# A two-layer graph attention kernel: projections behind the context, their low halves one step later

### What is the reference?

```python
x = node_fts
mask = rel_edges == 0
for k in range(L):
    q = jnp.einsum('bnd,fd->bnf', x, Wq[k]) + bq[k]
    kk = jnp.einsum('bnd,fd->bnf', x, Wk[k]) + bk[k]
    scores = jnp.einsum('bof,bif->boi', q, kk) / SCALE
    scores = jnp.where(mask, -1e10, scores)
    attn = softmax(scores, axis=2)
    attn = jnp.where(mask, 0.0, attn)
    ctx = jnp.einsum('boi,bid->bod', attn, x)
    ctx = jnp.einsum('bnd,ed->bne', ctx, Wc[k])
    x = layer_norm(x + ctx, ln_g[k], ln_b[k])
```

### What does the change do?

In TensorE's step the projections move from ahead of the context to behind it. In ScalarE's step their high parts move from ahead of the fp16 half to behind it. In VectorE's step the low parts of the step's projections are no longer made in the same step, but in the next one, right behind its masked maximum (those of the very first step stay where they were). The queue that issues the transposing DMA waits, for the first pair's first two tiles, until the projections that read the same buffers are made.

```diff
@@ sync, transpose(p, v)
                 sp.wait_ge(lows16_made, p * STEPS + (v + 1))
+                if p == 0 and v < L:
+
+                    sp.wait_ge(proj_made, FIRST_GROUPS)
                 if v >= RING:
@@ scalar, step(p, last, g)
                                          accum_out=row_sum[:, r:r + 1]).then_inc(probs_made, 1)
-                projections(p, groups_of(last, g))
                 if exists(p, last, g):
...
                     nc.scalar.activation(halves16[g % 2][:, 0, :], probs_ps[:, :], ACT.Identity,
                                          scale=UP).then_inc(highs16_made, 1)
+                projections(p, groups_of(last, g))
+
@@ vector, step(p, last, g)
                                                    accum_out=neg_max[:, r:r + 1]).then_inc(masked, 1)
+
+                if g == TILES and p > 0:
+                    projections(p - 1, groups_of(False, STEPS + TILES - 1))
+                elif g > 1 or p > 0:
+                    projections(p, groups_of(last, g - 1))
                 if exists(p, last, v):
...
                     graph_scale(graph)
-                projections(p, groups_of(last, g))
+                if p == 0 and g == 0:
+                    projections(p, groups_of(last, g))
                 if exists(p, last, g):
@@ tensor, step(p, last, g)
                     done.then_inc(scores_made, 1)
-                for group in groups_of(last, g):
-                    projection(p, last, *group)
                 u = g - LAG
...
                     done.then_inc(ctx_made, 1)
+                for group in groups_of(last, g):
+                    projection(p, last, *group)
```

### What did one profiled run look like?

One profiled execution on the slowest core, in us unless ns is written; L12 is line 12 of the kernel. 1 busy time (PEld: TensorE's weight loads), 2 busy tenths in 40 slices (PEclk: granted clock), 3 DMA queues, 4 the chain that ended last, 5 costly groups with the idle time before them and its releaser, 6 DMA issues.

```text
span 771.2 us, 14766 instructions
## 1 busy us (share of the span) xinstructions
PE 737.5 (96%) x5278; PEld 634.5 (82%) x5278; DVE 666.2 (86%) x1500; ACT 386.2 (50%) x582; POOL 463.7 (60%) x780
## 2 busy tenths in 40 slices
PE   8589999999999999999999999999999999999994
PEld 7467888887888888888888888888788888888873
DVE  6599889988999888998899988998899988888775
ACT  3255554544554545554455555454445454554541
POOL 5638666555666665655565665655565656565676
PEclk9799999999999999999999999999999999999999
DMA  8595895546997679453999588554699854546664
GB/s 305 163 246 112 173 189 131 110 98 158 226 237 166 133 192 190 84 109 88 234 222 226 111 174 185 134 109 99 148 233 237 165 106 86 105 89 103 130 137 96
DMA packets 295817, 120.31 MB, mean 156 GB/s; under 512 B 270016, under 2 KB 287424, under 8 KB 295744
## 3 DMA queue, kind: packets, MB, share of 16 engines
q1 hardware_dynamic: 295520, 118.84, 72.1%
q0 software_dynamic: 224, 0.53, 0.2%
HBM read 43.52 MB, written 8.39 MB: 67 GB/s over the span
## 4 chain that ended last, share of the span: by engine, by line
PE 71%; DVE 10%; issue 6%; ACT 5%; DMA 4%; SPq 2%; POOL 2%; DVEq 0%; ACTq 0%
PE proj_ps L721 18%; PE ctx_ps L821 11%; PE ctx_ps L823 11%; PE ctx_ps L822 11%; PE scores_ps L800 6%; PE scores_ps L801 6%; PE scores_ps L803 6%; DVE masked_scores L611 3%; DMA spread<-peaks 3%; PE proj_ps L763 3%; ACT halves L505 2%; DVE halves L675 2%; DMA landing<-halves 2%; ACT probs_ps L495 1%; SPq L331 1%
## 5 line engine op out<-in xcount | busy, mean ns | idle before, releaser
L495 ACT ACTIVATE probs_ps<-masked_scores,neg_max 128x1024 f32<-128x1024 f32 x128 | 143.1, 1118 | 339.1 <-DVE neg_max L611 339.1
L821 PE MATMUL ctx_ps<-z,landing 128*128 128x256 f16 x1024 | 279.8, 273 | 3.2 <-DVE y L633 1.8
L822 PE MATMUL ctx_ps<-z,landing 128*128 128x256 f16 x1024 | 279.1, 273 | 0.0
L823 PE MATMUL ctx_ps<-z,landing 128*128 128x256 f16 x1024 | 279.1, 273 | 0.0
L675 DVE SCALAR_TENSOR_TENSOR halves<-probs_ps,halves 128x1024 f16<-128x1024 f32 x128 | 156.7, 1224 | 24.3 <-ACT halves L505 21.5
L611 DVE CUSTOM_DVE_ANT_0 masked_scores<-scores_ps,penalty 128x1024 f32<-128x1024 f32 x128 | 156.4, 1222 | 11.9 <-PE scores_ps L803 3.4
L432 POOL TENSOR_TENSOR var_eps<-moments,eps 128x1 f32<-128x1 f32 x126 | 23.9, 189 | 234.7 <-DVE moments L662 234.7
L505 ACT ACTIVATE halves<-probs_ps 128x1024 f16<-128x1024 f32 x128 | 130.0, 1016 | 7.4 <-DMA landing<-halves 7.2
L821 PEld LDWEIGHTS ctx_ps<-z,landing 128*128 128x128 f16 x1024 | 100.0, 98 | 28.1 <-issue 13.2
L800 PE MATMUL scores_ps<-k_high,q_high 128*128 128x512 f32 x256 | 112.0, 437 | 1.9 <-DVE neg_max L611 1.7
L823 PEld LDWEIGHTS ctx_ps<-z,landing 128*128 128x128 f16 x1024 | 100.2, 98 | 11.6
(11 more groups left out here) (102 smaller groups left out, 1222.7 us busy)
## 6 DMA issues: line engine op xcount, KB each, us to landing
adj_in<-in_adj SPq DMA_DIRECT2D x56, 512.0 KB, 4.7
nodes<-in_x SPq DMA_DIRECT2D x32, 256.0 KB, 3.7
out<-nodes SPq DMA_DIRECT2D x32, 256.0 KB, 4.8
nodes<-in_adj SPq DMA_DIRECT2D x8, 512.0 KB, 7.1
landing<-halves SPq DMA_TRANSPOSE x128, 4.5
landing<-in_L_gnn_Wc SPq DMA_DIRECT2D x2, 256.0 KB, 5.6
landing<-in_L_gnn_Wq SPq DMA_DIRECT2D x2, 128.0 KB, 5.1
landing<-in_L_gnn_Wk SPq DMA_DIRECT2D x2, 128.0 KB, 5.1
```

The lines of the kernel that those rows point to most:

```text
L495: nc.scalar.activation(probs_ps[:, :], masked_scores[:, :], ACT.Exp, bias=neg_max[:, r:r + 1], scale=-1.0, accum_out=row_sum[:, r:r + 1]). ...
L821: nc.tensor.matmul(ps, high, zz[:, i, 0, :], start=i == 0, stop=False)
L822: nc.tensor.matmul(ps, high, zz[:, i, 1, :], start=False, stop=False)
L823: done = nc.tensor.matmul(ps, low, zz[:, i, 0, :], start=False, stop=i == TILES - 1)
```

### How fast was the old version?

| | |
|---|---|
| median of 3 runs | 773.51 us (771.86 to 774.13) |
| profiled execution, its own time | 772.98 us |
| its span | 771.2 us |
| TensorE busy | 737.5 us (96%) |
| VectorE busy | 666.2 us (86%) |
| ScalarE busy | 386.2 us (50%) |
| GpSimd busy | 463.7 us (60%) |
| mean granted clock of TensorE | 0.991 |
| TensorE waits 62 to 735 us, for xT_low (L536) | 3.3 us, 5 times, longest 1.1 |
| TensorE waits 62 to 735 us, for k_low (L533) | 2.6 us, 3 times, longest 0.9 |

### Did it help?

The edit cost 1.6% of the run time.

The changed kernel takes 786.15 us, median of 4 runs (784.62 to 786.68); the kernel before took 773.82 us in the same series (771.86 to 774.47). The ratio is 1.0155, with a 95% interval of 1.0135 to 1.0176: 12.3 us slower. The profiled execution took 786.68 us with a span of 784.8 us, at a mean granted clock of 0.985.

The account below looks back on a forecast made before the run. The prediction took TensorE to bound the kernel where the change acts. It summed 773.5 + 11.5 (late projections) - 4 (old waits) - 1 (start) = 780 us, range 770 to 786.

Parts of the forecast that it names:

- 2.81 us after the scores: In VectorE's step: when xT's low half would be ready, making a projection behind the 24 context matmuls 0.2 us late.
- The price of one such start: On TensorE, a projection starting late for xT: 0.4 to 0.5 us each time, taken as 0.41 us.
- 11.5 us: On TensorE: 28 stalls, two a stage, at q's first and k's second half, add this much in all.
- the pair of credits: Two savings on TensorE: about 4 us of waits for VectorE's low halves, and 1 us at the start.
- The 4 us: TensorE's waits for VectorE's low halves of projections, eight and 5.9 us in all: about 4 us of them given back.
- over 2 us of slack: ScalarE and the transposing DMA were said to have this much to spare either way.
- The 1 us at the start: First stage, where VectorE sets the pace and no longer waits for ScalarE's halves: 1 us saved.
- The way to the other side: Low halves come a quarter microsecond sooner, no stall arises, old waits go: 766.6 us; chance 0.22 of over 0.3% faster.

### Why was the prediction right in kind and too small?

The main cause of the 12.3 us is that two projections in every stage now come up on TensorE before their operand is ready. The prediction said so: the low half of the last step's xT follows the masked maximum and the z low half, is ready 2.81 us after the scores, and meets a TensorE that needs it after the 24 context matmuls, so that q's first and k's second half start late. The trace shows 2.85 us against 2.55, a wait of 0.30 us in the third and the seventh step of a stage. The Trainium skill, TensorE: Matmul & The Clock Gate, Part 2, section Step-by-step: what each phase is for, says that TensorE pulls weight loads ahead of running matmuls but keeps the matmuls in order. The trace agrees as far as it goes: no matmul passes the late one; its weight load did not pass the wait either, and no weights were loaded for 0.34 us ahead of it. With only xT exchanged with z in the steps that make both, so that its low half comes 0.67 us sooner, the kernel took 776.62 us, 9.5 us less, and an ordinary stage 45.18 instead of 45.81 us, all else in the new order. That is shown, not argued.

The price of one such start was taken too high. The prediction had 0.2 us of wait and 0.29 us of slower matmuls, and took 0.41 us from them. It read the 0.29 us in the chain of waits, where six projection matmuls behind a wait take 1.66 us against 1.37; the chain has 1.66 us for the late projection of the changed kernel too, but from its start to that of the next scores are 1.49 us, and 1.47 us where xT came first and nothing was late. So a late start costs its wait of 0.30 us and some 0.02 us more. The step did grow by 0.43 us, close to the 0.41 named, but that is in part luck, as about 0.1 us of it has nothing to do with the wait. A first scores or projection matmul behind the context, or behind the transposes that make xT, starts 0.31 us ahead of the second instead of 0.23. The step had one such place before (its scores, behind the context) and has two now (its scores, behind the transposes, and its projection, behind the context).

For the fourteen stages behind the first that is 8.8 us of late starts, by the run with xT ahead (0.63 us a stage), where the prediction had 11.5 us, and 1.1 us more (0.08 us a stage) that this run did not give back: 9.9 us.

The step that failed is the pair of credits that were set against it, 4 us of old waits given back and 1 us won at the start. With the 11.5 us they made 6.5 us of the forecast where 12.3 us were measured.

- The 4 us. The prediction counted TensorE's old waits for low halves as gone. Seven of the eight, 4.8 of 5.9 us, stand in the three stages where VectorE, once a pair, makes the peaks, waits for a DMA and computes two scales; with that work left out of the kernel before, one of the waits for low halves is left, 1.1 us in the first stage. The three stages behind that work took 2.5, 3.3 and 2.6 us more than an ordinary one before, 8.4 us together, and 2.7, 3.7 and 2.6 us more after, 8.9 us: nothing was given back. Around the second of them, 366 to 385 us of the changed kernel, the waits are:

```profile
ACT halves L507 <- DMA landing<-halves: 5.9, 2, 4.4
...
DVE halves L685 <- ACT halves L507: 4.4, 2, 2.9
...
PE ctx_ps L829 <- DMA landing<-halves: 1.4, 1, 1.4
```

and before, 358 to 378 us:

```profile
PE proj_ps L721 <- DVE k_low L533: 0.9, 1, 0.9
PE proj_ps L721 <- DVE xT_low L536: 0.7, 1, 0.7
```

  TensorE now waits there for the late transposed halves, in the context, where the prediction had given the transposing DMA over 2 us of slack, and further on, as before, for k's low half (1.9 us in three waits of the whole run, 2.6 before). With the scale work of the later pairs left out, these three stages fell to the ordinary 45.81 us in the new order and 45.10 in the old: that work makes the delay, and the order only chooses which instruction bears it. Between that work and the late halves stands the queue that issues the DMAs, in order. Before it spreads the second graph's peaks it waits until VectorE has read the first graph's; changed kernel, 356 to 390 us, and then the kernel before, 348 to 382 us:

```profile
SPq L322 <- DVE bound L592: 7.0, 1, 7.0
```

```profile
SPq L322 <- DVE bound L588: 5.7, 1, 5.7
```

  A tile whose fp16 halves were ready at 363.59 us is transposed behind that only from 370.51 us on. How much of the delay is this queue's and how much VectorE's own time, no run separates, as both went together.

- The 1 us at the start. The prediction had VectorE set the pace of the first stage and save its waits for ScalarE. The new order made TensorE wait there: q of the third step stands behind xT for 4.2 us instead of 1.5, the scores of the fourth step stand behind q, and TensorE has its lower clock for some 7 us around it (0.73 and 0.71 of full speed granted in 42 to 48 and 48 to 54 us). Put back to the old order in the first eight steps alone, that stretch took 41.17 instead of 42.92 us (before: 41.07), and the kernel 784.99 us, 1.2 us less, which is inside the spread of the runs. So by the traces the term was +1.9 us instead of -1. With xT ahead of z the stretch took 41.09 us too, though the wait was still 3.7 us: the clock was low for about half as long (0.79 and 0.93 granted in the same windows).

The way to the other side that the prediction named, low halves that come a quarter of a microsecond sooner, is what the exchange of xT and z brought about, by two thirds of a microsecond. The late starts went, and still the kernel took 3.2 us more than the one before (ratio 1.0035): nothing of the old waits came back, as the three stages behind the scale work took 9.1 us more than its ordinary ones, and the ordinary ones took 1.1 us more in all. Where the rest of the 3.2 us comes from is not shown. The measured 786.15 us lies at the upper end of the range, just beyond its 786.

What the change did do is take VectorE out of step with ScalarE: its waits for high parts, 33.1 us before, are gone from the list. In their place VectorE waits for scores, 69.0 us instead of 3.4, and the time did not fall. With the low halves ahead of the maximum instead, they join a ring of maximum, exponentials and both halves, and the kernel took 784.49 us. So the place behind the maximum had a reason; of the new orders that were run, the one with xT first was the fastest.

### What carries over to other kernels?

Where one engine is busy without a gap, moving its work later frees nothing; ask of each instruction that moves whether its operand, made by an engine that moved too, is still there in time, and lay the two paths side by side from their common start (here 2.85 us of VectorE against 2.55 us of TensorE). When several results queue up on the other engine, put first the one that the bottleneck needs first. And do not count a wait as given back before its cause is known: a wait that follows from a delay moves to whatever now comes next. A stall is priced from start to start, with and without the wait, and not from a view whose pieces are cut differently behind a wait.

### What did the runs show of the hardware?

- A wait of 0.30 us costs TensorE 0.32 us here (2.85 + 1.49 us from the context to the next scores, against 2.55 + 1.47 where nothing was late), and the view of idle matmuls names only 2.0 us in 6 such waits where the weight loads name 11.5 us in 29. The ends of matmuls are modelled, so a short stall hides in the "busy" time; the idle time ahead of a weight load shows it.
- The first fp32r matmul (128x512) straight behind the fp16 context starts 0.31 us ahead of the second with no wait, where the later ones are 0.23 us apart; behind the wait of 0.30 us it is 0.34 us.
- In the first stage a longer wait cost more than itself. Behind the wait of 4.2 us the matmuls of the projection start 0.43 us apart, and so do those of the scores behind it, where they are 0.23 us apart later in the run; from the windows of both kernels (length, then busy time of TensorE, weight loads, VectorE, ScalarE, GpSimd, the granted clock, DMA share, GB/s), after and then before:

```profile
42.00:48.00 6.00, 2.46 (x6) 1.97 (x7) 5.83 (x16) 3.16 (x5) 3.13 (x1) 0.73 1.05 263
```

```profile
42.00:48.00 6.00, 4.54 (x18) 3.09 (x19) 5.83 (x16) 2.73 (x4) 3.63 (x1) 1.00 0.99 243
```

  TensorE, idle for more than half of these 6 us, is granted 0.73 of full speed, in part of the time the lower of its two levels (1.2 GHz), where the kernel before kept 2.4 GHz; at the lower level the q group and the scores behind it took nearly twice as long (0.43 against 0.23 us a matmul).
